# A recurrent gated block: two denominators move to VectorE, two gamma products to TensorE, a residual to GpSimd, and the order of the queues changes

### What is the reference?

```python
xn = (x - m) / jnp.sqrt(v + eps)                 # x: 16 sequences, 512 steps, 128 features, f32
rkv = jnp.einsum('blh,hu->blu', xn, W_rkv) + b_rkv
r, k, v = jnp.split(rkv, 3, axis=-1)
r = jax.nn.sigmoid(r); k = jnp.exp(k); kv = k * v
u = jnp.concatenate([kv, k], axis=-1)
gamma = jnp.exp(nu_log + gamma_log) - 1.0
a = jnp.broadcast_to(lam, u.shape)
_, y = jax.lax.associative_scan(combine, (a, u), axis=1)     # y[t] = lam * y[t-1] + u[t]
u1, u2 = jnp.split(y, 2, axis=-1)
s = (u1 + gamma * kv) / (u2 + gamma * k + 1e-06) * r @ W_o + b_o
xq, xs = _mx_quantize(xn); wq, ws = _mx_quantize(w)          # fp6 grid, blocks of 32
g = _silu((xq * xs) @ (wq * ws).T + bias)
out = x + s * g
```

### Which lines change?

The denominators of sequences 14 and 15 are finished on VectorE in one instruction each (den = k * gamma + den), in place of a gamma k on ScalarE and an addition on GpSimd. The gamma kv of 13 and 15 goes from VectorE to TensorE. The residual of sequence 4 goes from VectorE to a copy on ScalarE and an addition on GpSimd. The gamma k of sequence 1 goes from GpSimd to ScalarE, and one normalised tile of sequence 2 from ScalarE to GpSimd. The orders of all five queues change in many places; the diff below has the lists and the last part of each engine's order. The parts not shown move calls within a queue, in the sync queue of loads, transposes and stores as well; the residuals of 9 and 11 stand ahead of the last two ratios, and their stores move up.

```diff
--- before.py
+++ after.py
@@ -34,33 +34,33 @@
     CHAIN = "DPPLL"
     QUANT_BATCHES = [(0, 1), (1, 2), (2, 4), (4, 8), (8, 12), (12, 16)]
 
-    ACT_TILES = [[0, 1]] + [[0, 1, 2]] + [[0, 1, 2, 3]] + [[0, 1, 2]] * 2 + [[0, 1]] * 2 + [[0, 1, 2]] * 9
-    POOL_TILES = [[3]] * 2 + [[]] + [[3]] * 2 + [[2, 3]] * 2 + [[3]] * 9
+    ACT_TILES = [[0, 1]] + [[0, 1, 2]] * 4 + [[0, 1]] * 2 + [[0, 1, 2]] * 9
+    POOL_TILES = [[3]] * 5 + [[2, 3]] * 2 + [[3]] * 9
     DVE_TILES = [[2]] + [[]] * 15
 
-    GKV_DVE = [3, 8, 11, 13, 15]
-    DEN_DVE = []
-    GK_ACT = [10, 11, 12, 13, 14, 15]
+    GKV_DVE = [3, 8, 11]
+    DEN_DVE = [14, 15]
+    GK_ACT = [1, 10, 11, 12, 13]
     RATIO_DVE = []
 
     def batch_of(batches, n):
         return next(i for i, (lo, hi) in enumerate(batches) if lo <= n < hi)
 
 
-    RES_POOL = [2, 5, 8, 9, 11]
+    RES_POOL = [2, 4, 5, 8, 9, 11]
     RES_DVE = [n for n in range(SEQS) if n not in RES_POOL]
     PRODUCTS = 2
...
@@ -509,7 +509,8 @@
                     .then_inc(gk_ready, m)
 
             def denominator(n, m=1):
-                wait_gk(pool, n + m - 1)
+                for i in range(n, n + m):
+                    wait_gk(pool, i)
                 pool.wait_ge(den_scanned, n + m)
                 nc.gpsimd.tensor_tensor(ring(den, n, m), ring(den, n, m), ring(gk, n, m), ALU.add)\
                     .then_inc(den_ready, m)
...
-            denominator(8, 2)
             ratio(6, 2)
+            residual(4)
+            ratio(8, 2)
+            quantise(12, 2)
+            denominator(10, 2)
             residual(5)
-            quantise(12, 2)
             dequantise(10, 2)
-            denominator(10, 2)
-            ratio(8, 2)
             quantise(14)
             quantise(15)
             dequantise(12, 2)
+            residual(8)
             ratio(10, 2)
-            residual(8)
             denominator(12, 2)
-            denominator(14)
-            denominator(15)
+            residual(9)
             dequantise(14)
             ratio(12, 2)
+            dequantise(15)
+            residual(11)
             ratio(14)
-            dequantise(15)
             ratio(15)
-            residual(9)
-            residual(11)
...
+            scan_den(12)
+            residual(7)
+            key_values(13)
             gamma_kv(11)
-            residual(7)
+            gating(8)
             receive(11)
-            scan_den(12)
+            key_values(14)
+            scan_den(13)
             scan_num(12)
-            gating(8)
-            key_values(13)
-            receive(12)
-            scan_den(13)
             scan_den(14)
             gating(9)
+            receive(12)
+            scan_den(15)
             scan_num(13)
-            scan_den(15)
-            gamma_kv(13)
+            denominator(14)
             gating(10)
-            key_values(14)
             receive(13)
             residual(10)
             scan_num(14)
             gating(11)
+            denominator(15)
             key_values(15)
             receive(14)
             scan_num(15)
-            gamma_kv(15)
+            gating(12)
             receive(15)
-            gating(12)
             gating(13)
+            residual(12)
             gating(14)
-            residual(12)
             residual(13)
             gating(15)
...
-            gates(9)
             exp_phase()
-            inverse(8, 2)
             keys(13)
+            logarithm(10, 2)
             keys(14)
-            logarithm(10, 2)
             keys(15)
             inverse(10, 2)
             silu_phase()
             gates(10)
+            copy_out(8)
             receptance(13)
-            copy_out(8)
             gamma_k(12, 2)
             gates(11)
-            gamma_k(14)
+            gates(12)
+            copy_out(9)
             receptance(14)
             receptance(15)
-            copy_out(9)
-            gamma_k(15)
-            gates(12)
             exp_phase()
             logarithm(12, 2)
             inverse(12, 2)
             logarithm(14)
+            inverse(14)
             logarithm(15)
-            inverse(14)
+            copy_out(11)
             inverse(15)
-            copy_out(11)
             silu_phase()
             gates(13)
...
-            values(11)
-            ffn(8)
-            untranspose(5)
-            transpose_xn(15)
-            values(12)
-            gamma_kv(9)
             project(6)
+            gamma_kv(10)
+            ffn(9)
+            untranspose(6)
             receptance(11)
             receptance(12)
-            untranspose(6)
-            ffn(9)
-            gamma_kv(10)
             project(7)
             keys(13)
+            values(13)
+            untranspose(7)
             keys(14)
-            untranspose(7)
             keys(15)
+            project(8)
+            values(14)
             ffn(10)
-            values(13)
-            project(8)
+            untranspose(8)
             receptance(13)
-            gamma_kv(12)
-            untranspose(8)
             ffn(11)
             project(9)
+            gamma_kv(12)
+            ffn(12)
+            untranspose(9)
             receptance(14)
             receptance(15)
-            untranspose(9)
-            ffn(12)
             project(10)
-            values(14)
+            gamma_kv(13)
+            untranspose(10)
             ffn(13)
-            untranspose(10)
+            project(11)
             values(15)
-            project(11)
             gamma_kv(14)
             untranspose(11)
             ffn(14)
             project(12)
             project(13)
-            project(14)
+            gamma_kv(15)
             ffn(15)
             untranspose(12)
+            project(14)
             untranspose(13)
             project(15)
             untranspose(14)
```

More of the change, by code:

```diff
@@ L372, in _ @@
             turn_q(0)
-            turn_q(1)
             scale_out(1)
             scale_in(0)
+            turn_q(1)
+            scale_out(2)
             scale_in(1)
-            scale_out(2)
+            scale_in(2)
             turn_q(2)
             turn_q(3)
-            scale_in(2)
+            scale_out(3)
             store(0)
-            scale_out(3)
             scale_in(3)
@@ L385, in _ @@
             turn_q(5)
-            store(1)
             turn_q(6)
             turn_q(7)
-            store(2)
+            store(1)
             scale_out(4)
-            store(3)
-            scale_in(4)
             turn_q(8)
             turn_q(9)
+            store(2)
+            scale_in(4)
+            store(3)
             turn_q(10)
@@ L398, in _ @@
             scale_out(5)
+            store(6)
             scale_in(5)
-            store(5)
             turn_q(12)
             turn_q(13)
-            store(6)
             store(7)
+            store(5)
             turn_q(14)
@@ L407, in _ @@
             store(8)
+            store(9)
             store(10)
+            store(11)
             store(12)
-            store(9)
             store(13)
-            store(11)
             store(14)
@@ L531, in _ @@
             normalise(0)
+            small_constants()
             normalise(1)
-            small_constants()
             inv_std(2)
@@ L536, in _ @@
             quantise(0)
-            quantise(1)
+            normalise(2)
             normalise(3)
             gamma_k(0)
+            quantise(1)
             deviations(3)
             denominator(0)
-            gamma_k(1)
             inv_std(3)
-            quantise(2, 2)
             normalise(4)
             normalise(5)
+            normalise(6)
             dequantise(0)
-            normalise(6)
             normalise(7)
+            quantise(2, 2)
+            gamma_k(2, 2)
             dequantise(1)
             deviations(4)
-            gamma_k(2, 2)
             ratio(0)
+            denominator(1)
             dequantise(2, 2)
-            denominator(1)
             denominator(2, 2)
@@ L559, in _ @@
             normalise(9)
+            ratio(1)
+            quantise(4, 2)
             normalise(10)
             normalise(11)
-            ratio(1)
-            quantise(4, 2)
-            gamma_k(4, 2)
             normalise(12)
-            ratio(2, 2)
             quantise(6, 2)
@@ L570, in _ @@
             normalise(15)
+            gamma_k(4, 2)
             gamma_k(6, 2)
+            ratio(2, 2)
             dequantise(4, 2)
-            residual(2)
             denominator(4, 2)
             quantise(8, 2)
+            residual(2)
             dequantise(6, 2)
+            quantise(10, 2)
             ratio(4, 2)
-            quantise(10, 2)
             gamma_k(8, 2)
             denominator(6, 2)
+            denominator(8, 2)
             dequantise(8, 2)
-            denominator(8, 2)
             ratio(6, 2)
+            residual(4)
+            ratio(8, 2)
+            quantise(12, 2)
+            denominator(10, 2)
             residual(5)
-            quantise(12, 2)
             dequantise(10, 2)
```

(227 more changed lines are left out.)

### What did one profiled run look like?

The page is one execution under the profiler, slowest core; times in us unless marked ns, Lnnn a source line. Parts: engine busy times, 40 slices in busy tenths (PEclk is TensorE's granted clock), DMA queues, the critical chain, the costliest instruction groups (busy, mean ns, idle before and its releaser), DMA issues.

```text
span 111.9 us, 1606 instructions
## 1 busy us (share of the span) xinstructions
PE 103.2 (92%) x351; PEld 52.1 (47%) x351; DVE 103.1 (92%) x159; ACT 96.6 (86%) x170; POOL 98.1 (88%) x101
## 2 busy tenths in 40 slices
PE   4997879999999979999999999999999999999940
PEld 4954344545454236464653454544353453434520
DVE  3699998999999969999999999999999999999980
ACT  4149999999999998999999999999999899999200
POOL 2178998999699999999999999999999999988930
PEclk9999999999999999999999999999999999999998
DMA  3999994465002069931399742059993302020087
GB/s 63 315 327 345 406 261 110 117 120 138 4 0 94 12 161 199 202 71 23 105 267 204 98 93 95 7 145 205 179 140 111 76 0 100 0 94 0 0 299 264
DMA packets 15415, 15.25 MB, mean 136 GB/s; under 512 B 9767, under 2 KB 10670, under 8 KB 15022
## 3 DMA queue, kind: packets, MB, share of 16 engines
q1 hardware_dynamic: 15248, 15.01, 52.3%
q10 hardware_dynamic: 158, 0.13, 0.4%
HBM read 8.72 MB, written 4.33 MB: 117 GB/s over the span
## 4 chain that ended last, share of the span: by engine, by line
PE 51%; DVE 18%; ACT 13%; issue 9%; DMA 3%; POOL 2%; SPq 1%; DVEq 0%; ACTq 0%; POOLq 0%
PE taken_ps L1216 22%; PE so_ps L1278 7%; PE v_ps L1254 7%; PE num_ps L1262 6%; PE turned_ps L1189 4%; ACT xn L923 4%; DVE stats L613 4%; DMA wf_sb<-in_L_ffn_weight_dram 3%; PE so_ps L1284 3%; DVE gate L737 3%; DVE num_ps L715 3%; ACT den L985 2%; DVE den L703 2%; DVE x_all L742 2%; ACT gate L979 2%
## 5 line engine op out<-in xcount | busy, mean ns | idle before, releaser
L1216 PE MATMUL taken_ps<-xnT,wrkv_sb 128*128 128x512 f32 x64 | 31.9, 596 | 0.0
L520 POOL TENSOR_TENSOR mixed<-mixed,den 128x1024 f32<-128x1024 f32 (+1 forms) x10 | 19.3, 1929 | 1.2 <-DVE mixed L730 0.7
L715 DVE TENSOR_TENSOR_SCAN num_ps<-own_ps,kv 128x512 f32<-128x512 f32 x16 | 19.4, 1213 | 0.0
L514 POOL TENSOR_TENSOR den<-den,gk 128x1024 f32<-128x1024 f32 (+1 forms) x10 | 19.2, 1934 | 0.0
L703 DVE TENSOR_TENSOR_SCAN den<-own_ps,k 128x512 f32<-128x512 f32 x16 | 19.0, 1205 | 0.0
L923 ACT ACTIVATE xn<-x_all,shift,rstd 128x128 f32<-128x128 f32 x46 | 19.0, 489 | 0.0
L499 POOL TENSOR_TENSOR xdT<-qT_slots,xdT 128x1024 f32<-128x1024 fp8e4 (+1 forms) x10 | 17.5, 1754 | 0.9 <-DMA xdT<-scale_rows 0.9
L1254 PE MATMUL v_ps<-xnT,wrkv_sb 128*128 128x512 f32 x32 | 16.4, 595 | 0.0
L1216 PE MATMUL taken_ps<-xdT,wdT 128*128 128x512 f32 x32 | 16.3, 594 | 0.0
L904 ACT ACT_TABLE_LOAD x12 | 15.4, 1283 | 0.9 <-PEq L1439 0.7
L1216 PEld LDWEIGHTS taken_ps<-xnT,wrkv_sb 128*128 128x128 f32 x64 | 11.0, 190 | 10.3 <-issue 9.6
(11 more groups left out here) (86 smaller groups left out, 163.7 us busy)
## 6 DMA issues: line engine op xcount, KB each, us to landing
out_dram<-x_all SPq DMA_DIRECT2D x16, 256.0 KB, 2.2
x_all<-in_L_attn_inputs_dram SPq DMA_DIRECT2D x15, 256.0 KB, 5.4
xdT<-scale_rows SPq DMA_DIRECT2D x12, 256.0 KB, 4.5
xdT<-scale_rows SPq DMA_DIRECT2D x8, 64.0 KB, 2.1
xdT<-scale_rows SPq DMA_DIRECT2D x4, 128.0 KB, 2.8
qT_slots<-q_slots SPq DMA_TRANSPOSE x16, 2.8
wrkv_sb<-in_L_attn_W_rkv_dram SPq DMA_DIRECT2D x1, 192.0 KB, 4.2
x_all<-in_L_attn_inputs_dram SPq DMA_DIRECT2D x1, 128.0 KB, 2.8
```

The lines of the kernel that those rows point to most:

```text
L514: nc.gpsimd.tensor_tensor(ring(den, n, m), ring(den, n, m), ring(gk, n, m), ALU.add)\
L520: nc.gpsimd.tensor_tensor(ring(mixed, n, m), ring(mixed, n, m), ring(den, n, m), ALU.mult)\
L715: nc.vector.tensor_tensor_scan(num_ps[:, :], lam_ps.to_broadcast([P, W]), kv[:, n % KS, :], 0.0, ALU.mult, ALU.add).then_inc(num_scanned, 1)
L1216: nc.tensor.matmul(taken_ps[i % 2][:, :], weights, moving, start=True, stop=True).then_inc(filled, 1)
```

### How fast was the old version?

| what | value |
|---|---|
| time, median of 3 | 113.31 us (113.23 to 113.53) |
| the profiled execution, its time | 113.7 us |
| the profiled execution, its span | 111.9 us |
| busy: TensorE / VectorE / ScalarE / GpSimd | 103.2 / 103.1 / 96.6 / 98.1 us |
| largest shares of the chain that ended last | TensorE 51%, VectorE 18%, ScalarE 13%, issue 9% |
| granted TensorE clock, mean | 0.995 |

### What happened to the run time?

The edit cost 1.7% of the run time.

The changed kernel takes 115.25 us, median of six runs (114.59 to 116.89), against 113.26 for the kernel before (112.6 to 113.53). The ratio is 1.0172, 95% interval 1.0137 to 1.0206: slower by about 2.0 us. One of the six, 116.89 with a granted clock of 0.98, was disturbed and is left out of the ratio; the other five have a median of 114.91. The profiled execution of after (114.59) is the fastest of its six, that of before (113.7) is above its median; so the spans, 112.8 and 111.9 us, show only half of the loss.

What follows compares the result with a forecast made beforehand. It took VectorE and GpSimd as the bounds on the path to the end; +0.06, about 0, -0.4 to +1.0 and up to 0.5 freed summed to about -0.3 us, giving 113.0 us, range 111.9 to 114.2.

Steps and rivals of the forecast that it cites:

- the term that priced the two denominators on VectorE at 0.75 us each: VectorE: swaps the gamma kv of 13 and 15 (0.75 us each) for two denominators, taken at the same 0.75.
- The queue of VectorE ahead of the last scan: VectorE before the last numerator scan ends (101.94): 0.75 and 0.69 us less, 1.50 more, so about +0.06.
- Behind the last scan: VectorE after the last scan: gamma kv on TensorE takes 1.12 for 0.75, gating of 12 fills the wait: about 0.
- up to 0.5 us earlier than at 105.45: Last projection, waiting until 105.45 for ScalarE to drain the last FFN product: the dequantise comes sooner, freeing up to 0.5.
- The other bound: GpSimd up to the last ratio's end (104.86): +1.0 us of work against about 1.4 us of fillable waits: -0.4 to +1.0.
- The strongest way to the slower side: GpSimd can't fill its waits, last ratio ends 1.0 later at 105.9, 0.3 of order lost in the middle: 114.0 us.
- the 0.3 us forecast: Whole kernel: the sum of the terms on the path to the end, about -0.3 us.

### Why was the prediction wrong?

The prediction was 113.0 us (111.9 to 114.2), slightly faster. The kernel became 1.7% slower, at 115.25 us, outside the range.

**The main cause** is the term that priced the two denominators on VectorE at 0.75 us each, by the mean of another instruction of the same kind. They took 2.05 and 1.01 us. The instruction that served as the measure, gamma kv (748 ns on average), reads one of its tensors from PSUM; the denominator reads both, k and den, from SBUF, and it ran beside GpSimd instructions that read SBUF too. It ended each time only 0.54 to 0.56 us after the GpSimd instruction that was in flight, and made the next one on GpSimd 0.45 us longer. With one input of these two instructions read from PSUM (another value, at the same size and place) and the order of all queues untouched, they took 0.72 and 0.74 us, and the kernel took 113.43 us, a ratio of 1.0014 (0.9982 to 1.0046) to the kernel before. That is the whole measured loss, 1.0172, within the intervals. The counterpart was seen once: with these two denominators alone moved in the kernel before (115.85 us, ratio 1.0192), the second of them, both inputs in SBUF, fell on a moment when GpSimd was idle, and took 0.74 us.

The Trainium skill, on its page "SBUF — State Buffer", section "Who interferes with whom", says that a DVE instruction with two SBUF inputs contends with a GpSimd instruction that reads SBUF, since its second input comes through a read interface that the two share, and that one with at most one SBUF input, outside the modes that use two ports, does not. The traces agree with both halves: 2.05 us against 0.72 us at the same place in the queues.

**The queue of VectorE ahead of the last scan.** The prediction had the last scan move by +0.06 us: one gamma kv and one residual less, two denominators at 0.75 us more. It moved by +0.94 (100.71 to 101.65), and with the PSUM operand by -0.52 (to 100.19). Between the scans of 13 and 15 the instructions at their old means give 1.17 us less; with the PSUM operand the stretch went from 9.24 to 8.07 us, just that, and with the wait it took 9.59. VectorE is all but full in this stretch, so nearly the whole excess of 1.56 us went to the end: the last residual started at 109.61, and at 108.19 without the wait.

**Behind the last scan** the prediction said "about 0"; it was +0.5 us (7.45 to 7.96). One reason given for this zero was that the gating of 12 fills VectorE's wait for gamma kv of 15, which now runs on TensorE. It did not: VectorE still stood idle for 0.90 us before the last receive. But this was not what cost the 0.5 us, as with the product back on VectorE the stretch still took 7.92 us, with TensorE waiting 0.56 us for ScalarE ahead of the last FFN product. What changed stands behind that product. In the traces the projection of 14 now follows it and the transposes of 12 in TensorE's queue, and starts at 105.69, while in before the projections of 13 and 14 ran together from 101.84. From the start of the last FFN product to that of the last projection it took 1.89 us before, and 2.59 after, with the PSUM operand too. That this order is the reason was not run by itself.

**GpSimd and the last projection.** The prediction let the last projection start up to 0.5 us earlier than at 105.45, since the dequantise behind the last FFN product comes sooner. The dequantise did come sooner (99.76, before 102.04), but the last FFN product started later (104.39, before 103.56), and the last projection at 106.98. Even with the PSUM operand, where the FFN product started at 102.97 and ScalarE drained it 0.6 us sooner than before, the last projection started no sooner, at 105.56. The other bound was the last ratio, with GpSimd's own work at +1.0 us. It ended 1.83 us later (106.69, before 104.86), after 1.25 us of waiting for VectorE's last receive; with the PSUM operand it ended at 105.28. Yet by the traces it did not hold the last projection up either. With the PSUM operand and gamma kv of 15 back on VectorE, the last ratio ended at 104.48 and the last projection still started only at 105.36. In this run, in the changed kernel and with the PSUM operand alone, it started 0.43 to 0.44 us after the transposes of 13 ahead of it. So what came last was TensorE's own queue, which the prediction did not count as a bound.

**The strongest way to the slower side** was named as GpSimd unable to fill its waits, at 114.0 us. The side was right, the mechanism was not: 1.41 of the 1.83 us by which the last ratio ended later went away with the denominators' wait on VectorE, and the last projection did not wait for that ratio.

**What the rest of the change is worth.** With the wait taken out it is worth nothing that can be measured (1.0014, 0.9982 to 1.0046), against the 0.3 us forecast, and the parts aren't free to be mixed. The scan of 13 started at 91.19 to 91.52 in three traces with the old order ahead of it and at 92.00 to 92.73 in five with the new one, although VectorE does 1.26 us more ahead of it (a denominator scan and a kv moved up, a residual gone): by the medians, 91.47 and 92.12, the changes ahead of this point win about 0.6 us (no run says which of them), and the 0.5 us behind the last scan give most of it back. The prediction had no term for the stores. From the end of the last residual to the end of the span it took 2.8 to 3.1 us in the four traces with the residuals of 9 and 11 and their stores at the end, and 2.4 to 2.5 us in the four with them moved up. So this move seems worth some 0.3 to 0.6 us; it was not run by itself. The two denominators moved alone in the kernel before, with the PSUM operand and so without the wait, still cost 1% (115.07 us, ratio 1.0105, 1.0056 to 1.0155). With the denominators back on ScalarE and GpSimd, and the residuals of 9 and 11 and their stores back at the end, the changed kernel still had a ratio of 1.0108 (1.002 to 1.0197), and GpSimd then came 0.8 us later to the ratio of 12 and 13 than before the change.

### What carries over to other kernels?

Before moving a two-input instruction to VectorE, look where its inputs lie, and price it only by rows of the same kind of operands; if both lie in SBUF and GpSimd is busy, this case gives what is left of the GpSimd instruction in flight and 0.55 us behind it (up to 2.23 us in place of 0.75), and 0.45 us more for the next instruction on GpSimd. Such a wait has no idle time of its own in the profile: it shows as one instruction whose duration differs from its group's mean, and as an end a fixed time after the other engine's end. Before the change every two-input VectorE instruction of 512 columns in this kernel had one operand in PSUM, down to the decay column that the scans read; the move broke that.

### What did the runs show of the hardware?

- VectorE's den = k * gamma + den, 128 by 512 in f32: 0.74 us with both tensors in SBUF and GpSimd idle (one case); 1.00 to 2.23 us in the five cases where a GpSimd instruction was in flight, in each of them ending 0.54 to 0.56 us after that instruction; 0.72 to 0.75 us with one tensor in PSUM, whatever GpSimd did. It wrote to SBUF in all of them.
- The hold goes the other way too: the GpSimd instruction that begins as VectorE gets its turn took 1.72 and 1.62 us in the changed kernel, for 1.28 and 1.17 without it, so 0.45 us longer, less than the 0.74 us of the instruction it waits for.
- GpSimd's instruction that is already in flight isn't slowed: 2.35 and 2.36 us beside a waiting VectorE, as in the groups without one.
